# ScalarE's function tables loaded by hand, and two kinds of VectorE work of the quantised attention given to ScalarE

### What does this kernel compute?

```python
def _dequant_matmul(x, qw, scales):
    w = (qw.astype(jnp.float32) - ZERO) * jnp.repeat(scales, GS, axis=0)
    return x @ w
...
q = _dequant_matmul(hidden_states, qw_q, scales_q).reshape(b, s, NH, HD).transpose(0, 2, 1, 3)
k = _dequant_matmul(hidden_states, qw_k, scales_k).reshape(b, s, NKV, HD).transpose(0, 2, 1, 3)
v = _dequant_matmul(hidden_states, qw_v, scales_v).reshape(b, s, NKV, HD).transpose(0, 2, 1, 3)
...
scores = jnp.einsum('bhqd,bkhd->bhqk', q, k) / math.sqrt(HD)
scores = jnp.where(causal[None, None], scores, jnp.finfo(scores.dtype).min)
attn = jax.nn.softmax(scores.astype(jnp.float32), axis=-1).astype(q.dtype)
ctx = jnp.einsum('bhqk,bhkd->bhqd', attn, v)
return _dequant_matmul(ctx, qw_o, scales_o)
...
x = x + _L0_xattn_ref(_layernorm(x, axis=-1), ...)
x = x + _L0_attn_ref(_layernorm(x, axis=-1), ...)
x = x + _L0_ffn_ref(_layernorm(x, axis=-1), ...)
```

### What does the change do?

In g the VectorE path for one pair of each set is gone, so that ScalarE scales the second bank of every pair, by four 128x128 activations. The normalising of the probabilities goes from one 128x512 VectorE operation to four 128x128 ScalarE activations; VectorE keeps the reciprocal, two steps of the loop earlier, and the normalising is two steps later.

```diff
+WAVES, POWERS = "silu_and_others", "natural_log_exp_and_others"
...
         @block.scalar
         def _(act):
+            act.preload_act_table_set(WAVES)
             act.dma_start(ident[:, :], t["ident"]).then_inc(ident_loaded, 16)
...
             act.activation(sc[:, 0:2, :], sc[:, 0:2, :], ACT.Sin).then_inc(sin_done, 1)
+            act.preload_act_table_set(POWERS)
...
         @block.scalar
         def _(act):
+            act.preload_act_table_set(WAVES)
             read.copy_x(act, banks[0:4], 0)
...
                     silus(done // 8)
+                    if done // 8 == M_BLOCKS - 1:
+                        act.preload_act_table_set(POWERS)
...
-    Z_VECTOR = (4,)
...
-        def by_vector(p):
-            return p % SET_PAIRS in Z_VECTOR and p not in FIRST
-
         def wait_z(eng, p):
-            count = sum(1 for x in range(p + 1) if by_vector(x) == by_vector(p))
-            eng.wait_ge(z_done_dve if by_vector(p) else z_done, count)
+            eng.wait_ge(z_done, p + 1)
...
-        SCORES, MAX, EXP, NORMALISE, TURN, COPY, VALUES, HIGH, LOW, SUM, SUM_ADD = 0, 0, 6, 10, 16, 18, 24, 28, 32, 36, 38
+        SCORES, MAX, EXP, INVERT, NORMALISE, TURN, COPY, VALUES, HIGH, LOW, SUM, SUM_ADD = 0, 0, 6, 8, 12, 16, 18, 24, 28, 32, 36, 38
...
-                if by_vector(p):
-                    dve.wait_ge(st.codes_used, 2 * p + 2)
-                    if p >= ZB:
-                        dve.wait_ge(z_added, added_after[p - ZB])
...
-                    dve.tensor_tensor(z[p % ZB][:, :, :, :],
-                                      scalar_bank(turn_of_pair[p])[:, :].rearrange("p (e j n) -> p e j n", e=2, j=2),
-                                      scales.unsqueeze(3).broadcast_to([P, 2, 2, P]), ALU.mult).then_inc(z_done_dve, 1)
...
-            def normalise(i):
+            def invert_sums(i):
                 dve.wait_ge(exp_done, i + 1)
+                if i:
+                    dve.wait_ge(prob_done, i)
                 dve.reciprocal(rinv[:, :], rsum[:, :]).then_inc(rinv_done, 1)
-                dve.wait_ge(rinv_done, i + 1)
-                dve.tensor_tensor(E[:, :, :], E[:, :, :], rinv[:, :].unsqueeze(2).broadcast_to([P, REP, P]), ALU.mult)\
-                   .then_inc(prob_done, 1)
...
         @block.scalar
         def _(act):
+            act.preload_act_table_set(POWERS)
             for c in range(4):
...
             def pair(n, k0, p):
-                if by_vector(p):
-                    return
                 bank = scalar_bank(turn_of_pair[p])
...
+            def normalise(i):
+                act.wait_ge(rinv_done, i + 1)
+                for j in range(REP):
+                    last = act.activation(E[:, j, :], E[:, j, :], ACT.Copy, scale=rinv[:, j:j + 1])
+                last.then_inc(prob_done, 1)
...
         @block.scalar
         def _(act):
+            act.preload_act_table_set(POWERS)
             act.wait_ge(env["router_loaded"], 16)
```

More of the change, by code:

```diff
@@ L1161, in grouped_query_attention @@
         z_done = s.sem("z_done")
-        z_done_dve = s.sem("z_done_vector")
         z_added = s.sem("z_added")
@@ L1534, in _ @@
             for i in Q_SET:
-                items += [(step(i, MAX), lambda i=i: row_max(i)), (step(i, NORMALISE), lambda i=i: normalise(i)),
+                items += [(step(i, MAX), lambda i=i: row_max(i)), (step(i, INVERT), lambda i=i: invert_sums(i)),
                           (step(i, LOW), lambda i=i: context_low(i)), (step(i, SUM_ADD), lambda i=i: add_sums(i))]
@@ L1619, in _ @@
             for i in Q_SET:
-                items += [(step(i, EXP), lambda i=i: exponent(i)), (step(i, COPY), lambda i=i: copy_turned(i)),
+                items += [(step(i, EXP), lambda i=i: exponent(i)), (step(i, NORMALISE), lambda i=i: normalise(i)), (step(i, COPY), lambda i=i: copy_turned(i)),
                           (step(i, HIGH), lambda i=i: context_high(i))]
```

### Where does the old version spend its time?

The page is one execution under the profiler, slowest core; times in us unless marked ns, Lnnn a source line. Parts: engine busy times, 40 slices in busy tenths (PEclk is TensorE's granted clock), DMA queues, the critical chain, the costliest instruction groups (busy, mean ns, idle before and its releaser), DMA issues. The chain is left out here.

```text
span 500.6 us, 11288 instructions; the slowest of 8 cores (494.8 to 500.6 us)
## 1 busy us (share of the span) xinstructions
PE 415.6 (83%) x3969; PEld 362.5 (72%) x3969; DVE 408.1 (82%) x988; ACT 300.2 (60%) x892; POOL 300.9 (60%) x257
## 2 busy tenths in 40 slices
PE   3949896879799499996697897997899999679776
PEld 2838775867687499986696776886788887658565
DVE  3877608367864978899999999899999999585995
ACT  1545733447566156786576766668867987064662
POOL 0353002468641229898799888687879899354652
PEclk9968787678888778998799999999999999768999
DMA  7999930147884189999999999899999999990001
GB/s 194 337 340 317 327 117 1 48 143 231 234 273 164 21 236 309 339 336 317 333 337 336 310 331 326 257 299 332 310 333 338 315 324 337 334 286 7 1 0 43
DMA packets 37724, 122.26 MB, mean 244 GB/s; under 512 B 7442, under 2 KB 7954, under 8 KB 37412
## 3 DMA queue, kind: packets, MB, share of 16 engines
q1 hardware_dynamic: 34434, 120.45, 74.5%
q10 hardware_dynamic: 3234, 1.09, 1.0%
HBM read 120.99 MB, written 0.52 MB: 243 GB/s over the span
## 5 line engine op out<-in xcount | busy, mean ns | idle before, releaser
L230 POOL TENSOR_TENSOR WL<-ring,WH 128x512 fp32r<-128x512 f32 x54 | 74.1, 1387 | 71.8 <-ACT WH L221 71.7
L1687 PE MATMUL g_bank<-g_low_XH,ring 128*128 128x128 f16 x768 | 99.8, 229 | 17.7 <-DVE g_low_acc L1410 16.9
L1410 DVE SCALAR_TENSOR_TENSOR g_low_acc<-g_bank,g_low_ST,g_low_acc 128x128 f32<-128x128 f32 x380 | 102.1, 338 | 5.0 <-PE g_bank L1688 3.6
L1688 PE MATMUL g_bank<-g_low_XL,ring 128*128 128x128 f16 x768 | 99.9, 229 | 0.0
L1687 PEld LDWEIGHTS g_bank<-g_low_XH,ring 128*128 128x128 fp8e4 x768 | 78.4, 103 | 24.2 <-issue 20.4
L221 ACT ACTIVATE WH<-ring 128x512 fp32r<-128x512 f32 x116 | 67.8, 626 | 25.7 <-PE f_bank L247 15.6
L1688 PEld LDWEIGHTS g_bank<-g_low_XL,ring 128*128 128x128 fp8e4 x768 | 79.0, 103 | 1.4 <-issue 1.3
L230 DVE TENSOR_TENSOR WL<-ring,WH 128x512 fp32r<-128x512 f32 x62 | 58.7, 979 | 25.1 <-ACT WH L221 25.0
L1361 POOL TENSOR_TENSOR g_low_acc<-g_low_acc,g_z 128x512 f32<-128x512 f32 (+1 forms) x54 | 67.6, 1252 | 12.8 <-ACT g_z L1585 5.8
L1687 PE MATMUL g_bank<-g_CH,ring 128*128 128x128 f16 x512 | 62.1, 219 | 5.8 <-DVE g_low_acc L1410 2.0
L1410 DVE SCALAR_TENSOR_TENSOR g_acc_o<-g_bank,g_low_STO,g_acc_o 128x128 f32<-128x128 f32 x248 | 66.2, 337 | 0.1
(11 more groups left out here) (340 smaller groups left out, 892.5 us busy)
## 6 DMA issues: line engine op xcount, KB each, us to landing
ring<-in_g_stream SPq DMA_DIRECT2D x160, 512.0 KB, 9.2
ring<-in_m_stream SPq DMA_DIRECT2D x26, 512.0 KB, 19.0
ring<-in_f_stream SPq DMA_DIRECT2D x24, 512.0 KB, 18.7
ring<-in_a_stream SPq DMA_DIRECT2D x8, 512.0 KB, 15.8
residual<-in_x SPq DMA_DIRECT2D x4, 256.0 KB, 5.1
early<-in_a_read SPq DMA_DIRECT2D x1, 1024.0 KB, 12.0
early<-in_m_read SPq DMA_DIRECT2D x1, 1024.0 KB, 5.4
early<-in_g_scale_rows SPq DMA_DIRECT2D x1, 768.0 KB, 7.2
```

The costliest lines, as they stand in the source:

```text
L230: eng.tensor_tensor(self.WL[n % PART_SLOTS][:, :], self.tile(name, t), f32(self.WH[n % PART_SLOTS][:, :]), ALU.subtract).then_inc(self.lo_ ...
L1410: dve.scalar_tensor_tensor(out=dst, in0=src, scalar=scale, in1=dst, op0=ALU.mult, op1=ALU.add)\
L1687: pe.matmul(y, codes[:, c], high, start=True, stop=False)
L1688: mm = pe.matmul(y, codes[:, c], low, start=False, stop=True)
```

### How long did it take before?

| | before |
|---|---|
| time, median of 3 runs | 502.67 us (501.77 to 503.44) |
| the profiled execution's own time | 502.42 us |
| its span, slowest core (core 2) | 500.6 us |
| spans of all cores | 494.8 to 500.6 us |
| PE busy | 415.6 us (83%) |
| DVE (VectorE) busy | 408.1 us (82%) |
| ACT (ScalarE) busy | 300.2 us (60%) |
| POOL (GpSimd) busy | 300.9 us (60%) |

### Faster or slower?

Faster: a run takes 3.2% less time than it did.

The changed kernel took 486.42 us (median of four runs, 483.69 to 489.78) against 502.84 us for the kernel before, measured alongside. The ratio is 0.9677 (95% interval 0.9644 to 0.9711): 16.4 us less.

A forecast was written before the change was run, and what follows sets the result against it. The prediction took VectorE to bound the quantised attention. From 502.7 us it subtracted 10 us for the moved work and 3 us for table loads, giving 490 us, 8 times in 10 between 483 and 499.

The forecast's parts named there:

- g is paced by VectorE: Quantised attention, stage g: VectorE is the bound, busy 96.9 and 97.9 of 100 us in two stretches.
- 22.3 us off VectorE: Stage g: 19 scalings at 0.68 us (12.9 us) and 8 normalisings at 1.18 us (9.4 us) leave VectorE.
- 33 us on ScalarE: Stage g: ScalarE gains 21.6 us for 19 times four scaling activations and about 11 us for 32 normalising activations.
- a bit over half: Attention: share of the ideal gain counted on, 10 us, because three nearly equally full engines would wait for each other more.
- ideal gain of 18 us: Attention stage: perhaps 18 us gained, 16 us over both stretches, if the fullest engine stayed busy 97% of the time.
- three engines that are tied together in order and wait for each other: Attention: VectorE, GpSimd and ScalarE within a few per cent, linked by three banks per half; gain cut to 10 us.
- The loads in a and m: Table loads of 1.28 us ahead of Ln and the second Exp stand in waiting chains; removing them gives about 3 us.
- the new loads stand mostly where ScalarE waits anyway: Hand-written table loads: the added ones fall mostly in ScalarE's waiting time; no separate cost or gain was summed.
- The slower end, 508 us by waits at every attention hook: Attention: ScalarE holds back GpSimd and TensorE, 2 us at each of 8 hooks plus 10 us smaller waits; slower: 0.10.

### Why the time came out at 486 us

The main cause of the 16.4 us is twofold. First, VectorE, which paces the quantised attention g, was relieved: g fell from 263.5 to 256.1 us (7.4 us, medians over the cores), and with the scalings and the normalising moved but the tables loaded automatically it was 257.7 us. Second, the six table loads by hand gave the rest outside g: put alone into the kernel before, with g at 264.7 us, they took 2.6 us from stage m, 1.7 us from the stretch up to it, and 4.1 us from the expert stage f, where one load happens to keep GpSimd's work out of VectorE's way. The forecast of 490 us, 483 to 499, holds the time. Part of that is luck: its gains were 10 us in g, 3 in a and m and none in f, 13 in all, and the stages show 7.4, 5.0 and 4.2, 16.6 in all, so that the excess in g hid part of what was missing elsewhere.

**That g is paced by VectorE held, but less work moved than the forecast had it.** From the busy times of groups of instructions it took 22.3 us off VectorE and put 33 us on ScalarE. Here is the whole of stage g on core 2 (stretch, its length, busy us of PE, weight loads, VectorE, ScalarE and GpSimd, then granted clock, DMA share, GB/s), in the kernel before and under it in the changed one:

```profile
175.17:439.46 264.29, 229.70 (x3029) 206.37 (x3029) 247.09 (x763) 182.61 (x668) 210.87 (x173) 0.94 0.99 319
```

```profile
169.04:425.36 256.32, 224.91 (x3030) 204.35 (x3029) 229.42 (x737) 208.58 (x776) 208.84 (x173) 0.95 0.99 325
```

VectorE's busy time fell by 17.7 us and ScalarE's rose by 26.0 us; the medians over the cores are 16.8 us (247.6 to 230.8) and 26.1 us (183.0 to 209.1). Successive instructions of an engine overlap a little, and the sum of a group counts that overlap wherever the neighbour is of another group. Without it the 27 removed operations held VectorE for 20.4 us, and the ones that stayed took some 3 us longer. With one kind moved at a time, ScalarE's busy time in g rose by 18.2 us for the 76 further scalings and by 8.4 us for the 32 normalisings, where 21.6 and about 11 were forecast.

**The gain in g was set at 10 us and was 7.4 us.** The mis-sized term is "a bit over half" of an ideal gain of 18 us; it was four tenths. Less than half of the 16.8 us of VectorE's busy time came back as time of the stage, for VectorE's idle time in g rose from 15.9 to 25.2 us. Moved alone, the scalings took 4.7 us from g and the normalising 3.2 us, together 7.9 us; both moved without the loads by hand took 5.8 us. These medians come from one execution each, of cores that differ by several us, so that the two add up is not shown beyond that. Part of what the balance costs is seen in the waits of the changed kernel, core 4, between 180 and 410 us (who waits, for whom: us in total, times, longest):

```profile
DVE g_rinv L1484 <- ACT g_E L1588: 6.1, 5, 1.3
POOL g_acc_o L1363 <- ACT g_z L1572: 5.8, 6, 1.5
PEld g_bank L1734 <- ACT g_E L1595: 5.4, 6, 1.1
...
PE g_bank L1734 <- ACT g_E L1595: 4.4, 6, 0.9
```

VectorE's reciprocal now waits 6.1 us for ScalarE's Exp (3.9 us on core 2), and TensorE's transposes 4.4 us for the normalising; neither was among the longest waits before. In the stretch from 300 to 400 us ScalarE is busy for 91.7 of 100 us and VectorE for 90.5, where it had been 97.9: no engine is as full there as VectorE was. That fits three engines that are tied together in order and wait for each other, the mechanism that the forecast named and gave too little weight. How much each wait takes from the gain was not measured.

**The loads in a and m were set at 3 us and gave about 5 us.** The mechanism, that loads ahead of Ln and Exp stand in chains for which the rest waits, was right. The timelines show 1.4 us out of the chain in a and 2.8 us in m, 4.2 us together, for three loads at 1.28 us, 3.85 us; the forecast rounded down. The Trainium skill's page "ScalarE: Activation LUTs", section "Table sets: the hidden batching unit", says that Exp and Ln are both in one set, so that one load serves both. The trace agrees: with that set loaded by hand no load stands between Exp and Ln. The automatic loads had switched sets in front of each. The remaining 0.8 us lies within the spread of the kernel's first stretch, which differs by several us from core to core.

**The step that failed: "the new loads stand mostly where ScalarE waits anyway".** It gave stage f nothing, and f fell from 61.0 to 56.8 us. The load at the start of f pushes back ScalarE's first weight split by 1.3 us, and that is the gain. It takes GpSimd's subtraction out of the time in which VectorE normalises the rows: the four operations took 4.87 us with it and 1.92 us without. Three runs show it. With the loads by hand alone f was 56.9 us. With the load of f taken out of the changed kernel, the four operations were back at 4.88 us and f at 59.6 us. And with the automatic loads, but ScalarE made to wait for the normalisation, they took 1.92 us, and f fell from 61.0 to 58.6 us.

The 4.2 us have two parts. In the first, TensorE's products start earlier. They wait for the low parts of the rows, which VectorE makes behind the normalisation, and the first one starts 6.5 us behind the start of f and no longer 8.4 us behind it, on every core. Cores of different kernels at the same granted clock, taken over the ten microseconds that begin 8 us behind the start of f, show its worth: at 1.00 f took 58.7 us with the normalisation disturbed (three cores) and 56.8 us, in the median, with the loads by hand; at 0.83 it took 59.6 us, in the median, with the normalisation disturbed and 57.7 us with the loads by hand (one core). Both differences are 1.9 us.

The second part is TensorE's clock in these ten microseconds, 0.65 to 0.83 before and 1.00 on all cores after. With the normalisation disturbed f took 58.7 us at 1.00, 59.6 us at 0.83 and, in the kernel before, 61.1 us at 0.65. That leaves about 2.3 of the 4.2 us to the clock. The run with the added wait agrees: with the products starting at the same moment, four cores at 1.00 had f at 57.8 to 58.1 us and four at 0.83 at 59.1 us.

What sets this clock is not shown. It goes together with the disturbance: over all profiled runs, 19 of the 24 cores with undisturbed normalisation were granted 1.00 there, and 3 of the 40 with disturbed. The pauses between TensorE's four bursts of transposes are not enough as the reason, though: those 3 cores had the bursts and 1.00, and 5 cores had all transposes in one piece and 0.83.

**The slower end, 508 us by waits at every attention hook, did not come.** The waits are there, but far below 2 us a hook on the path: with both moves and no change of tables the kernel still took 0.991 of the time before (0.9868 to 0.9953).

Open stays that the parts do not add up to the whole. The timed ratios are 0.9861 for the loads and 0.991 for the moves, which gives 0.977, and both together, measured in other runs, 0.9677. The stages of the profiled runs sum to 7.2 us less for the loads and 4.6 us less for the moves, but to 16.6 us less for both. In the timed executions behind the ratios the clock differs too: the mean over all cores was 0.892 before, 0.906 with the loads, 0.887 with the moves, and 0.927 in the changed kernel, against 0.894 once its load at the start of f was taken out. That load's removal cost about 9 us by the timed ratios, of which the stage f shows 2.8 us in the trace. Why the changed kernel got more of the clock isn't shown, nor whether it would again.

### What carries over to other kernels?

Find the engine that paces a stage and give its work away, but count on less than half coming back once a second engine comes close to it: here 7.4 us for 16.8 us. Read what such a move takes off an engine as its busy time over the whole stage; the sums of groups said 22.3 us. Where ScalarE alternates between functions of one shared set, load that set once by hand. At the start of a stage look at what runs beside the operation on the critical path: here a delay of 1.3 us on an engine that seemed free made 512-column VectorE operations nearly three times faster and gave the stage 2 to 4 us.

### What did the runs show of the hardware?

- VectorE's 128x512 f32 operation with two per-partition scalars takes 0.54 us from SBUF to SBUF when GpSimd is still, and three of four take 1.48 to 1.60 us when GpSimd subtracts two f32 tiles of 128x512 in SBUF; the first, which starts before GpSimd, takes 0.55 us. The Trainium skill's page "SBUF — State Buffer", section "SBUF: two separate sides", tells of a port pair that VectorE and GpSimd share as an exclusive lock, held for a whole instruction. The trace agrees with that: the two engines' instructions end in turn, and each disturbed VectorE operation is longer by about one microsecond, where GpSimd's own takes about 1.3 us.
- A table load is 1.283 us in every instance. The page "ScalarE: Activation LUTs" of the Trainium skill, section "What ACT_TABLE_LOAD costs", has the same figure and adds a drain of about 1.38 us. In this trace the drain doesn't show: a load at 154.45 us starts as the activation ahead of it ends and is followed by an activation at 155.75 us, 1.30 us later, and the measurement decides.
- TensorE's clock differed from core to core within one run of one kernel, at the same place of the program (1.00 on four cores, 0.83 on the others), where a stage of 58 us was 0.9 to 1.3 us longer on those at 0.83.
